# Final sums of a routed spline layer: fused strided multiply-adds on VectorE in place of a multiply and an add, and a transposed scratch tile

**Trace summary.** How to read it: one execution, slowest core, us unless ns; L and a number is a source line. 1 busy time by engine, 2 the same in 40 slices (tenths; PEclk the granted TensorE clock), 3 DMA queues, 4 the chain that set the end, 5 groups by cost and what they waited for, 6 DMA issues and landing times.

```text
span 749.5 us, 12189 instructions
## 1 busy us (share of the span) xinstructions
PE 685.5 (91%) x4610; PEld 558.7 (75%) x4618; DVE 486.8 (65%) x846; ACT 368.4 (49%) x829; POOL 318.0 (42%) x230
## 2 busy tenths in 40 slices
PE   0879998999999999998999999999999999999760
PEld 0768887888888888886777778888888888888640
DVE  6787787655656564456776766355344698766688
ACT  5567766565656666757464454322222323222234
POOL 5862786666666653101100063344344255435000
PEclk9999999999999999999999999999999999999955
DMA  9130010400000100000400023322322223200002
GB/s 341 47 114 29 29 31 29 198 29 29 30 29 30 29 30 2 1 2 1 169 0 1 1 73 129 127 85 87 124 85 84 85 85 126 89 39 0 1 0 112
DMA packets 11225, 47.45 MB, mean 63 GB/s; under 512 B 1888, under 2 KB 2208, under 8 KB 10656
## 3 DMA queue, kind: packets, MB, share of 16 engines
q1 hardware_dynamic: 11168, 46.68, 17.8%
HBM read 44.58 MB, written 2.10 MB: 62 GB/s over the span
## 4 chain that ended last, share of the span: by engine, by line
PE 76%; DVE 10%; ACT 7%; issue 3%; POOL 2%; DMA 1%; ACTq 0%; DVEq 0%; POOLq 0%
PE ps_qkv L149 11%; PE ps_qkv L151 10%; PE ps_qkv L150 10%; PE ps_kv L149 4%; PE ps_kv L150 4%; PE ps_kv L151 4%; PE ps_o L679 4%; PE ps_s L630 3%; PE ps_pt L149 2%; PE ps_pt L151 2%; PE ps_pt L150 2%; PE ps_pt L664 2%; PE ps_kv L664 2%; ACT probs L864 1%; POOL parts L517 1%
## 5 line engine op out<-in xcount | busy, mean ns | idle before, releaser
L1249 POOL TENSOR_TENSOR parts<-raw,parts 128x1536 fp32r<-128x1536 f32 (+1 forms) x38 | 115.3, 3040 | 154.0 <-ACT parts L1243 154.0
L149 PE MATMUL ps_kv<-parts 128*128 128x256 f32 (+1 forms) x256 | 91.2, 356 | 20.5 <-POOL parts L508 18.5
L149 PE MATMUL ps_qkv<-yT_h,parts 128*128 128x512 f32 x256 | 100.0, 391 | 0.3 <-POOL parts L1249 0.3
L151 PE MATMUL ps_qkv<-yT_h,parts 128*128 128x512 f32 x256 | 99.7, 389 | 0.0
L150 PE MATMUL ps_qkv<-yT_l,parts 128*128 128x512 f32 x256 | 99.6, 389 | 0.0
L1747 ACT ACTIVATE xf<-ps_qkv 128x512 f32<-128x512 f32 x32 | 19.1, 596 | 141.6 <-PE ps_qkv L151 141.6
L150 PE MATMUL ps_kv<-parts 128*128 128x256 f32 (+1 forms) x256 | 88.3, 345 | 0.0
L151 PE MATMUL ps_kv<-parts 128*128 128x256 f32 (+1 forms) x256 | 88.0, 344 | 0.0
L1801 DVE TENSOR_TENSOR z<-ps_qkv,xf 128x512 f32<-128x512 f32 x32 | 22.1, 691 | 86.0 <-PE ps_qkv L151 83.3
L1051 DVE TENSOR_REDUCE nmax<-ps_s 128x4 f32<-128x1024 f32 x31 | 37.9, 1224 | 56.8 <-PE ps_s L630 56.4
L508 POOL TENSOR_TENSOR parts<-c_raw,parts 128x1024 fp32r<-128x1024 f32 x16 | 38.4, 2403 | 75.5 <-ACT parts L753 75.3
(11 more groups left out here) (384 smaller groups left out, 1706.7 us busy)
## 6 DMA issues: line engine op xcount, KB each, us to landing
raw<-in_wffn SPq DMA_DIRECT2D x32, 768.0 KB, 4.3
c_raw<-in_ctxT SPq DMA_DIRECT2D x16, 512.0 KB, 3.4
raw<-in_wqkvT SPq DMA_DIRECT2D x1, 3072.0 KB, 11.3
raw<-in_wkvT SPq DMA_DIRECT2D x4, 512.0 KB, 8.5
out<-raw SPq DMA_DIRECT2D x8, 256.0 KB, 2.2
x_sb<-in_x SPq DMA_DIRECT2D x1, 1536.0 KB, 12.6
raw<-in_wq SPq DMA_DIRECT2D x1, 1024.0 KB, 6.5
raw<-in_wp SPq DMA_DIRECT2D x1, 1024.0 KB, 7.1
```

The source lines that it names most:

```text
L149: nc.tensor.matmul(out_ap, ll, rh, start=start, stop=False)
L151: return nc.tensor.matmul(out_ap, lh, rh, start=False, stop=stop)
L1249: ins = nc.gpsimd.tensor_tensor(f_l[:, n % NR, w], f_raw[:, n % NR, w], f32(f_h[:, n % NR, w]), ALU.subtract)
```

**Timings so far.**

- median of 3 runs: 750.95 us (750.57 to 750.95)
- the profiled execution: 751.37 us, span 749.5 us
- busy share of PE, DVE, ACT, POOL: 91%, 65%, 49%, 42%
- last matmul of the feed-forward part: ends about 706.5 us
- `delta` complete: 738.3 us
- VectorE busy from 738.3 to 746.9: 7.78 us of 8.60
- ScalarE busy from 738.3 to 746.9: 7.80 us of 8.60

**Task.**

```python
# xf: layer-normed rows; tile_idx: one of 64 tiles of 8 columns for each row
tok_dims = DIMS[tile_idx]                          # the 8 columns of the chosen tile
x_slice = jnp.take_along_axis(xf, tok_dims, axis=1)
...
delta = (b + s * x_local) * output_scale[tile_idx][:, None]      # 8 values for each row
out = jnp.zeros_like(xf).at[jnp.arange(N)[:, None], tok_dims].set(delta)
return x + out.reshape(B, S, D)
```

**Modification.** Tile 4 goes from ScalarE to VectorE, which so has five tiles. For its tiles VectorE no longer makes a product and a sum: for each of the 8 columns of a slice one fused operation multiplies the 64 one-hot values with that column's delta (a scalar for each partition) and adds every eighth value of `x_sb`, and writes every eighth value of the result. The order of the tiles is changed to fit. In `route_slice` the scratch tile is written with the 64 values of one column next to each other, so that the sum over them reads neighbours; this concerns all eight tiles.

```diff
-    ON_V, ON_A = [0, 1, 2, 3], [4, 5, 6, 7]
-    ORDER = [0, 1, 4, 2, 5, 3, 6, 7]
+    ON_V, ON_A = [0, 1, 2, 3, 4], [5, 6, 7]
+    ORDER = [0, 1, 5, 2, 3, 6, 4, 7]
...
     def route_slice(t):
...
-        dve.link(v.tensor_tensor(msk[:, t % 2].rearrange("p (k j) -> p k j", j=SLICE),
+        dve.link(v.tensor_tensor(msk[:, t % 2].rearrange("p (j k) -> p k j", j=SLICE),
                                  xf[:, t].rearrange("p (k j) -> p k j", j=SLICE),
                                  hot[:, t, :, None].broadcast_to([P, TILES, SLICE]), ALU.mult))
-        dve.mark(v.tensor_reduce(xs[:, t], msk[:, t % 2].rearrange("p (k j) -> p j k", j=SLICE), X, ALU.add))
+        dve.mark(v.tensor_reduce(xs[:, t], msk[:, t % 2].rearrange("p (j k) -> p j k", j=SLICE), X, ALU.add))
...
-    def spline_rows(engine, t):
-        return engine.tensor_tensor(y_o[:, t].rearrange("p (k j) -> p k j", j=SLICE),
-                                    hot[:, t, :, None].broadcast_to([P, TILES, SLICE]),
-                                    delta[:, t, None, :].broadcast_to([P, TILES, SLICE]), ALU.mult)
+    def spline_column(t, j):
+        by_slice = lambda s: s.rearrange("p (k j) -> p k j", j=SLICE)[:, :, j]
+        return nc.vector.scalar_tensor_tensor(by_slice(res[:, t]), hot[:, t], delta[:, t, j:j + 1],
+                                              by_slice(x_sb[:, t]), ALU.mult, ALU.add)
...
         for t in ORDER:
             if t in ON_V:
-                dve.link(spline_rows(v, t))
-            else:
-                v.wait_ge(s_rows, SLICE * (ON_A.index(t) + 1))
+                for j in range(SLICE):
+                    ins = spline_column(t, j)
+                ins.then_inc(s_res[t], 1)
+                continue
+            v.wait_ge(s_rows, SLICE * (ON_A.index(t) + 1))
             v.tensor_tensor(res[:, t], y_o[:, t], x_sb[:, t], ALU.add).then_inc(s_res[t], 1)
```

**Effect.** Change in run time: +0.37%.

The changed kernel takes 754.02 us (median of 14 runs) beside 751.19 us for the kernel before on the same chips. The ratio is 1.0037, with a 95% interval from 1.0026 to 1.0048: slower by 0.37%, or 2.8 us. The spans of the two profiled executions are 749.5 us before and 752.2 us after. Each kernel has a few executions that take about 3 us longer than its others (4 of 14 before, 2 of 14 after); the medians of the others are 751.03 and 754.01 us, 2.98 us apart.

What follows compares the result with a forecast made beforehand. The prediction took VectorE to set the end in the last stage: 750.95 us before, plus 3.1 for the fused operations and adds, less 0.2 for the late picks, gave 753.8 us, range 751.2 to 756.4.

Steps and rivals of the forecast that it cites:

- The limit: Last stage: VectorE sets the end before the change, waiting only 0.62 us for ScalarE; afterwards ScalarE is done long before.
- The price of one fused operation: VectorE, last stage: 0.14 us base, 0.055 to 0.06 for the scalar, 0.05 for stepped reading; 0.24 to 0.25 us each.
- strongest case for a faster kernel: Last stage and late picks: steps and scalar free, 0.14 us per fused operation, transposed write free; 748.8 us, chance faster 0.11.
- The base term: VectorE: a two-input operation of 64 elements is followed by the next 0.14 us later where no link stands between.
- The sum of the last stage: Forty fused operations, 9.7 us, and two adds, 1.2, start the last add at 10.9 us, not 7.8: plus 3.1.
- The picks: Four late picked slices: reduction may fall to 0.69 us, multiply grows by about as much; 0.2 us of gain.
- the prediction's sum: Whole kernel: 750.95 plus 3.1 for the last stage less 0.2 for the late picks, about 753.8 us.

**Why the prediction was right.**

The main cause of the slowdown is the price of VectorE's small fused multiply-adds: one 128-row tile costs VectorE 1.96 us as eight operations of 64 elements, where it cost 1.33 us as one multiply and one add of 512. In the changed kernel VectorE alone sets the end of this stage, so forty such operations delay the last add by 3.16 us (it starts 10.99 us into the stage, before 7.83), and the kernel goes from 751.19 to 754.02 us. At the 0.135 us of a plain 64-element operation eight of them would have cost 1.08 us, less than the old way; the per-partition scalar adds 0.50 us to a tile and the steps of eight about 0.38. Point by point:

- **The limit.** The prediction said that VectorE sets the end of the last stage and that ScalarE, relieved of a tile, would be done long before. ScalarE was done 5.1 us before the last add started, and VectorE did not idle in the stage. Right for the kernel after. For the kernel before it is loosely put: there ScalarE's 32 products took 7.80 us, and the last add waited 0.62 us for the last of them, so ScalarE set the end and VectorE was close behind. The sum does not suffer, since it sets VectorE's new work against the measured start of that add.
- **The price of one fused operation.** It was put together from three kinds of rows: 0.14 us from one start to the next for a 64-element operation, about 0.055 to 0.06 for a per-partition scalar (752 against 689 ns at 512 elements), and 0.05 for reading with a step of eight. That made 0.24 to 0.25 us; measured 0.245 (the first sixteen take 4.00 us, the last of them 0.33). With forms of the operation side by side in one kernel, the terms came out at 0.135 us, 0.062 us and 0.045 us. Right. The extra of the scalar does not vanish where the operations follow each other without a link; the prediction's strongest case for a faster kernel had needed that it does.
- **The base term and the notes.** The Trainium skill ("Vector Engine (DVE) Microarchitecture Reference", 5.2, Measured stream behaviour on trn2) gives 1.0417 ns per column plus about 75 ns for an instruction after queue overlap. An estimate from it for 64 columns is 0.142 us; this case's trace agrees for the plain form, with 0.135 us.
- **The sum of the last stage.** Forty operations and two adds were to start the last add at 10.9 us; it was 10.99.
- **The moved tile.** With five tiles on VectorE in the old way the last add starts 7.84 us into the stage, as before (7.83): VectorE's idle 0.62 us had room for it. With the fused form and only four tiles it starts 9.63 us into the stage. So about 1.8 us of the 3.16 comes from the fused form on four tiles and 1.36 from the fifth, which costs only because it is made in the fused form. The times alone are too wide to show this: 751.43 us for the first kernel and 753.38 for the second, beside 751.04 for the kernel before, with intervals of nearly 3 us.
- **The picks.** The prediction expected the transposed scratch tile to move the cost of the step from the reduction to the multiply, and took 0.2 us of gain. With that part alone the kernel took 750.95 us beside 751.04 (ratio 0.9991, interval 0.9975 to 1.0007); the reduction fell from 1.07 to 0.69 us, the multiply rose from 0.69 to 1.04, and the chain of four late picks became 0.16 us shorter. Right. The Trainium skill ("Vector Engine (DVE) Microarchitecture Reference", 5.2, Measured stream behaviour on trn2) has 1.05 ns per column for contiguous operands, 1.71 for a write that hops 4 KiB at every element and 2.50 for one that steps by 24 words. Estimates from it for 512 columns are 0.34 and 0.74 us more; the step here is 64 words, and the trace shows 0.35, so it agrees with the first.
- **Where the arithmetic left something out.** The price counted the stepped read but never the stepped write of the result. Nothing went wrong with it, because that write turned out not to move the pace (below), but that was not known. Had it cost what the stepped read does (0.045 us), forty of them would have added 1.8 us.

What stays loose: the prediction's sum was 2.85 us more than the time before, and the timed difference is 2.83 with an interval of about 2.0 to 3.6, so the closeness of the two is partly luck. The stage itself, read in the trace, is the sharper test. The prediction had 3.1 us more for it and 0.2 less for the picks, and the traces show 3.16 and 0.16. Single executions also differ by up to 1 us in when the last stage begins (738.35 us in the profiled one of the kernel before, 737.37 in that of the kernel with only the split changed); all comparisons of it here are counted from its own start.

**What to carry to other kernels.**

Fusing a multiply and an add saves a pass over the data, but if the fusion needs a scalar that changes every 64 elements, it trades two operations for eight: a fixed part of about 0.07 us and about 0.06 us for the scalar are paid each time. (The fixed part is an estimate: the next operation starts 0.60 us after a 512-element add and 0.135 us after a plain 64-element one, and the line through the two has 0.07 us left at no elements.) Price it by start-to-start times in a row of unlinked operations, not by busy times (0.33 us busy here, 0.245 apart), and add the scalar and the steps as separate terms. Writing a scratch tile transposed so that its reader goes in order pays only if the write is cheaper than the read: at 512 elements the two cost about the same here (0.35 us for the write, 0.38 for the read). And before work is moved between engines, count what the receiving engine pays for it in its present form: one tile more was free in the old form, where VectorE had 0.62 us of idle time for it, and cost 1.36 us in the new one.

**What the runs showed of the hardware.**

- A write with a step of eight values in a 64-element operation with a per-partition scalar made it busy for 328 ns, not 281, but left its pace at 0.196 us (0.197 without the step). A read with the same step raised both, to 325 ns and 0.242 us. In the 512-element multiply, where the next operation waits for the end, a write with a step of 64 values costs the full 0.35 us. Whether the wait or the longer step makes that difference, and why the small write hides, was not tested; no form here has a stepped write with a constant and an unstepped read.
- Stepped read and stepped write together cost hardly more than the read alone: 0.245 beside 0.242 us with delta. With a constant the two together cost 0.049 us (0.184 beside 0.135).
- A per-partition scalar costs VectorE 0.062 us of pace for each operation, with both steps (0.245 less 0.184, 0.061) as without.
- ScalarE's 64-element operations beside it do not slow VectorE's: in the changed kernel the fused operations are 0.245 us apart while ScalarE works (737.98 to 741.98) and 0.246 after ScalarE is done (from 747.01).
